# Transform tables of a fused decoder layer: fewer loaded, the rest made by sign copies

## The chip, the cores and the metric

The kernel runs on all eight cores of one Trainium2 chip. Each core takes two of the sixteen sequences (2 x 64 = 128 rows of 512 elements) and computes the whole layer for them; the cores don't exchange anything. The time is device microseconds of the slowest core. The engines of a core are TensorE (PE), VectorE (DVE), ScalarE (ACT), GpSimd (POOL) and SyncE (SP); here SP issues all loads, into one queue.

## The reference

Inputs are x and a context, both (16, 64, 512), float32, and the weights of an attention and of a low-rank-corrected feed-forward. Cut to what matters:

```python
def _L0_attn_ref(x):                          # x: (B, C, L), L = 512
    f = jnp.fft.rfft(xh, axis=-1)
    corr = jnp.fft.irfft(f * jnp.conj(f), n=L, axis=-1)      # autocorrelation of each row
    weights, delay = jax.lax.top_k(corr, 6)
    tmp_corr = jax.nn.softmax(weights, axis=-1)
    # sum over the six lags of tmp_corr * x rolled by the lag
    ...
x = _layernorm(x + _L0_attn_ref(x))
x = _layernorm(x + _L0_xattn_ref(x, ctx, Wq, Wk, Wv, Wo))    # 16 query heads, 4 key heads of 96,
                                                            # keys and values from context and x
x = _layernorm(x + _L0_ffn_ref(x, ...))       # silu(x W1) * (x W3), W2, each plus rank 2
```

## The kernel before

**Transforms as matrix products.** A row of 512 is held transposed, as four chunks of 128 elements on the partitions (`XT`). The first stage never calls an FFT: VectorE folds the chunks (L766 makes sums, L767 differences, tile `FOLD`), and TensorE multiplies them by cosine and sine tables. Frequencies with even number need four 128x128 tables (`FT[:, 0:4]`, loaded as `fwd_even`: cosine, minus sine, and both once more with alternate columns negated), those with odd number three (`FT[:, 4:7]`, `fwd_odd`: cosine, sine, minus sine). Every float32 product is two passes of the array, so the profile counts two MATMULs for each.

**The order of the first stage**, written out by hand on every engine, with semaphores between them:

1. TensorE: seven dummy products of zeros (`keep_busy`, L281), then `even_spectrum` (L230, four products, eight passes) and `odd_spectrum` (L235 to L237).
2. ScalarE squares both spectra (L561, tile `SQ`). TensorE turns the power spectrum into the autocorrelation of lags 0 to 128 with three cosine tables `CT` that lie in `CONSTS` (L294 to L298); the rest follows by symmetry.
3. VectorE: maximum, top six, weights, folded to `WF` (L772 to L787), while TensorE runs ten dummies and seven of the twelve products of the context's keys (`context_keys`, L259), which need `CTX` and the key weights `WK`.
4. TensorE transposes `WF` (`turn_pair`, L242) with the identity `EYE`, which also lies in `CONSTS`; ScalarE (L594) and VectorE (L789) copy the result to `WT`; two more key products; then `WT` goes through the same `even_spectrum` and `odd_spectrum`.
5. VectorE multiplies the two spectra (L797, L800), TensorE transforms back with `IT` (loaded as `inv_even`, four tables, and `inv_odd`, three; L319 to L325), and the result plus x, normalised, feeds the queries (L251) and all that follows.

ScalarE also keeps a copy of the first spectra (`keep_spectrum`, L568 to L574), in the time in which VectorE looks for the six lags.

**Loads.** All are issued by SP in program order (L196 to L221): xT, fwd_even, fwd_odd, consts, ctx, wk, inv_even, inv_odd, wv, b13, wq0 to wq3, wo0 to wo3, then what waits for on-chip work. The tables are laid out by `dft_tables` on the host.

The products of `even_spectrum`, where `im` is the real or imaginary part and `k` the chunk:

```python
for im in range(2):
    for k in range(2):
        ins = pe.matmul(dst[:, im * ROWS:(im + 1) * ROWS], FT[:, 2 * k + im], src[:, k, :], start=k == 0, stop=k == 1)
```

Of the kernel before, what the change touches and what calls it, by code (L numbers as in the profile page):

```python
# [14 lines left out]
P = 128  # L15
# [16 lines left out]
LP = 96  # L32
# [10 lines left out]
def dft_tables():  # L43
# [11 lines left out]
    fwd_even = np.stack([ere, eim, ere * alt, eim * alt], 1)  # L55
    fwd_odd = np.stack([co, so, -so], 1)
# [19 lines left out]
    consts = np.concatenate([ce / D, ci / D, cq / D, np.eye(P), power, np.full((P, 2), -0.5), low], 1)  # L76
    return tuple(a.astype(np.float32) for a in (fwd_even, fwd_odd, inv_even, inv_odd, consts))


def decoder_layer(nc, xT, ctxT, wkT, wvT, wqT, woT, w13, w2T, a13, b13, a2, fwd_even, fwd_odd, inv_even, inv_odd, consts, out):  # L80
    ctx = ExitStack()
    with ctx:
# [29 lines left out]
        IT, CONSTS = sb("IT", [7, P]), sb("CONSTS", [3 * LAGS + P + 7])  # L112
        CT = CONSTS[:, 0:3 * LAGS].rearrange("p (t n) -> p t n", t=3)
        EYE = CONSTS[:, 3 * LAGS:3 * LAGS + P]
        POWER = CONSTS[:, 3 * LAGS + P:3 * LAGS + P + 3]
        MINUS_HALF = CONSTS[:, 3 * LAGS + P + 3:3 * LAGS + P + 4]
        LOW_HI, LOW_LO = (CONSTS[0:LP, 3 * LAGS + P + i:3 * LAGS + P + i + 1] for i in (5, 6))
# [41 lines left out]
        names = ["xT", "ctx", "fwd_even", "fwd_odd", "inv_even", "inv_odd", "consts", "wk", "wv", "bs"]  # L159
# [5 lines left out]
        xs_copied, nyquist_kept, edges_set = sem("xs_copied"), sem("nyquist_kept"), sem("edges_set")  # L165
        lag_exp, sum6, wf_done, wt_ps, wt_act, wt_dve = (
# [25 lines left out]
        def _(sp):  # L192
# [32 lines left out]
        def _(pe):  # L225
            def even_spectrum(dst, src, done):

                for im in range(2):
                    for k in range(2):
                        ins = pe.matmul(dst[:, im * ROWS:(im + 1) * ROWS], FT[:, 2 * k + im], src[:, k, :], start=k == 0, stop=k == 1)  # L230
                ins.then_inc(done, 1)

            def odd_spectrum(dst, src, done):

                pe.matmul(dst[:, 0:2 * ROWS], FT[:, 4], src[:, 2:4, :].rearrange("p k r -> p (k r)"), start=True, stop=False)  # L235
                pe.matmul(dst[:, 0:ROWS], FT[:, 5], src[:, 3, :], start=False, stop=False)
                pe.matmul(dst[:, ROWS:2 * ROWS], FT[:, 6], src[:, 2, :], start=False, stop=True).then_inc(done, 1)  # L237
# [59 lines left out]
            pe.matmul(corr_b[1][:, 0:LAGS], SQ[:, 2, :], CT[:, 2, :], start=True, stop=False)  # L297
            pe.matmul(corr_b[1][:, 0:LAGS], SQ[:, 3, :], CT[:, 2, :], start=False, stop=True).then_inc(corr_ps, 1)  # L298
# [16 lines left out]
            pe.wait_ge(loaded["inv_even"], 16)  # L315
            pe.wait_ge(prods_done, 1)
            for half in range(2):
                for im in range(2):
                    ins = pe.matmul(even_b[:, half * ROWS:(half + 1) * ROWS], IT[:, 2 * half + im], PR[:, 0, im, :], start=im == 0, stop=im == 1)  # L319
            ins.then_inc(inv_ps, 1)  # L320
            pe.wait_ge(loaded["inv_odd"], 16)
            pe.wait_ge(prods_done, 2)
            pe.matmul(odd_b[:, 0:2 * ROWS], IT[:, 4], PR[:, 1].rearrange("p k r -> p (k r)"), start=True, stop=False)
            pe.matmul(odd_b[:, ROWS:2 * ROWS], IT[:, 5], PR[:, 1, 0, :], start=False, stop=False)
            pe.matmul(odd_b[:, 0:ROWS], IT[:, 6], PR[:, 1, 1, :], start=False, stop=True).then_inc(inv_ps, 1)  # L325
# [225 lines left out]
        def _(act):  # L551
# [7 lines left out]
            for part in range(2):  # L559
                act.wait_ge(spec_ps, part + 1)  # L560
# [436 lines left out]
```

## Time and profile before

| | |
|---|---|
| median of 3 runs | 82.15 us (81.8 to 82.25) |
| the profiled execution | 82.14 us, longest span 79.6 us (core 5) |
| spans of the cores | 77.9 to 79.6 us |
| TensorE busy, page of core 0 | 70.9 us, 89% |
| VectorE, ScalarE, POOL | 54%, 48%, 42% |
| read from memory | 13.42 MB, most of it in the first 48 us |
| loads before the key weights end | xT 256, fwd_even 256, fwd_odd 192, consts 261, ctx 256, wk 768 KB |

A span runs from the first to the last instruction of a core; the time of the execution is longer by what lies around it. In a timeline, a line is a group of instructions of one kind: its start, its length, the engine, the source line, the tiles, the count, and in brackets the idle time ahead of it with what ended it. The passes of TensorE overlap, so the length of a group is not count times one pass. "PEld" lines, left out here, are the loads of the stationary operand. The clock of TensorE has two levels, 1.2 and 2.4 GHz; the column for it reads 1.00 here even where the passes take twice as long, so the level is read from the length of equal groups.

### The profile page before, as it was taken

What the parts mean: (1) busy time and instruction counts of PE and PEld (TensorE: products, weight loads), DVE (VectorE), ACT (ScalarE), POOL (GpSimd) and SP (SyncE); (2) the same over time, 40 slices, a digit from 0 to 9 for tenths busy, and PEclk for the clock granted to TensorE, in tenths of its full rate; (3) what the DMA queues carried; (4) which work ended last, traced back from release to release, by engine and by line L of the source; (5) the groups of instructions that cost most, each with busy time, mean ns of one, the idle gap of its engine ahead of it and who ended that gap; (6) DMA issues with size and microseconds to landing.
All of it is one profiled execution on the core that took longest, in us unless ns stands there. A gap on an engine that the chain in (4) does not pass through costs nothing.

```text
span 79.3 us, 1315 instructions; the slowest of 8 cores (77.9 to 79.6 us)
## 1 busy us (share of the span) xinstructions
PE 70.9 (89%) x471; PEld 60.2 (76%) x472; DVE 42.8 (54%) x111; ACT 37.9 (48%) x101; POOL 32.9 (42%) x26
## 2 busy tenths in 40 slices
PE   3979999699899999999998999999999999999600
PEld 1359848678889958999987969888986899996300
DVE  1030079655306700343357997999968753796550
ACT  6101248105029089699889779995001436431000
POOL 7700020033359904920960972999960030400020
PEclk9999999999999999999999999999999999999995
DMA  0899999999999999999999720000000000000003
GB/s 4 270 125 237 302 306 337 322 331 325 297 307 334 316 362 344 295 366 336 236 298 369 327 98 11 0 0 8 0 0 0 0 0 0 0 0 0 0 0 132
DMA packets 3857, 13.88 MB, mean 175 GB/s; under 512 B 908, under 2 KB 1548, under 8 KB 3596
## 3 DMA queue, kind: packets, MB, share of 16 engines
q1 hardware_dynamic: 3708, 13.68, 55.0%
q10 hardware_dynamic: 144, 0.13, 0.5%
q8 instruction: 3, 0.05, 0.3%
q14 instruction: 2, 0.02, 0.1%
HBM read 13.42 MB, written 0.26 MB: 172 GB/s over the span
## 4 chain that ended last, share of the span: by engine, by line
PE 62%; DVE 13%; issue 12%; DMA 5%; ACT 2%; POOL 1%; POOLq 1%; DVEq 1%; SPq 0%
PE bank L251 14%; PE bank L377 11%; PE bank L354 5%; DMA FT<-in_fwd_even 5%; PE bank L230 4%; PE bank L265 3%; PE bank L481 3%; PE bank L372 2%; PE bank L363 2%; PE bank L281 2%; PE bank L319 1%; POOL HS L728 1%; PE bank L259 1%; PE bank L495 1%; PE bank L235 1%
## 5 line engine op out<-in xcount | busy, mean ns | idle before, releaser
L719 POOL TENSOR_TENSOR WOL<-WO,WOH 128x1536 fp32r<-128x1536 f32 x4 | 13.8, 3453 | 10.9 <-ACT WOH L615 10.9
L251 PE MATMUL bank<-XT,WQ 128*128 128x128 f32 x72 | 8.5, 275 | 0.0
L251 PEld LDWEIGHTS bank<-XT,WQ 128*128 128x128 f32 x72 | 8.3, 192 | 0.0
L281 PE MATMUL bank<-BUSY 128*128 128x512 bf16 x23 | 6.9, 455 | 1.3 <-DVE BUSY L762 1.2
L700 POOL TENSOR_TENSOR RSTD<-vh,CONSTS 128x1 f32<-128x1 f32 x3 | 1.7, 558 | 14.0 <-DVE vh L755 11.9
L377 PE MATMUL bank<-WOH,OTH 128*128 128x256 f32 x24 | 6.3, 300 | 0.0
L722 POOL TENSOR_TENSOR W13L<-W,WKVR 128x688 fp32r<-128x688 f32 (+1 forms) x2 | 6.2, 3146 | 0.0
L633 ACT ACTIVATE bank<-bank,nb 128x128 f32<-128x128 f32 x16 | 5.4, 338 | 1.7 <-DVE nb L826 1.6
L615 ACT ACTIVATE WOH<-WO 128x1536 fp32r<-128x1536 f32 x4 | 5.9, 1486 | 0.1
L826 DVE TENSOR_REDUCE nb<-bank 128x4 f32<-128x512 f32 x4 | 2.8, 692 | 5.8 <-PE bank L354 5.8
L377 PE MATMUL bank<-WOL,OTH 128*128 128x256 f32 x24 | 5.9, 280 | 0.0
L281 PEld LDWEIGHTS bank<-BUSY 128*128 128x128 bf16 x24 | 2.5, 110 | 4.2 <-issue 1.4
L377 PE MATMUL bank<-WOH,OTL 128*128 128x256 f32 x24 | 5.4, 285 | 0.0
L354 PE MATMUL bank<-KC,QC 96*128 96x128 f32 x32 | 4.4, 279 | 0.4 <-ACT QC L625 0.3
L377 PEld LDWEIGHTS bank<-WOH,OTH 128*128 128x128 f32 x24 | 4.3, 189 | 0.3 <-issue 0.2
L354 PEld LDWEIGHTS bank<-KC,QC 96*128 96x128 f32 x32 | 3.9, 191 | 0.8 <-issue 0.8
L377 PEld LDWEIGHTS bank<-WOL,OTH 128*128 128x128 f32 x24 | 4.2, 189 | 0.0
L372 PE MATMUL bank<-PT,VB 128*96 128x256 f32 x16 | 4.2, 384 | 0.0
L377 PEld LDWEIGHTS bank<-WOH,OTL 128*128 128x128 f32 x24 | 3.9, 188 | 0.2 <-DVE OTL L866 0.2
L841 DVE COPY PT<-bank 128x512 f32<-128x512 f32 x4 | 2.7, 686 | 2.1 <-PE bank L363 2.0
L666 ACT ACTIVATE XN<-ROWSB,m 128x512 f32<-128x512 f32 x1 | 0.7, 721 | 6.5 <-DVE m L897 6.5
L561 ACT ACTIVATE SQ<-bank 128x256 f32<-128x256 f32 x2 | 0.8, 384 | 6.1 <-PE bank L230 4.7
(179 smaller groups left out, 170.9 us busy)
## 6 DMA issues: line engine op xcount, KB each, us to landing
WQ<-in_wqT SPq DMA_DIRECT2D x4, 768.0 KB, 14.7
WO<-in_woT SPq DMA_DIRECT2D x4, 768.0 KB, 22.4
W<-in_w SPq DMA_DIRECT2D x1, 1376.0 KB, 11.1
A<-in_a SPq DMA_DIRECT2D x1, 1376.0 KB, 12.0
WKV<-in_wkT SPq DMA_DIRECT2D x1, 768.0 KB, 8.6
WKV<-in_wvT SPq DMA_DIRECT2D x1, 768.0 KB, 11.1
W<-in_w2T SPq DMA_DIRECT2D x1, 768.0 KB, 13.0
CONSTS<-in_consts SPq DMA_DIRECT2D x1, 261.0 KB, 6.5
```

Of the source, the lines that this page charges most:

```text
L230: ins = pe.matmul(dst[:, im * ROWS:(im + 1) * ROWS], FT[:, 2 * k + im], src[:, k, :], start=k == 0, stop=k == 1)
L251: ins = pe.matmul(dst[:, m * P:(m + 1) * P], wts[:, k, m * P:(m + 1) * P], act[:, k, :], start=i == 0, stop=i == KD - 1)
L281: pe.matmul(dst[:], BUSY[:, 0:P], BUSY[:], start=True, stop=True)
L354: ins = pe.matmul(s_b[v % 2][:, u * P:(u + 1) * P], q, KC[0:HD, v, 2 * b:2 * b + 2].rearrange("p a b -> p (a b)"), start=True, stop=True)
L372: ins = pe.matmul(pv_b[v][0:HD, b * 2 * P:(b + 1) * 2 * P], VB[:, b, v * HD:(v + 1) * HD], PT[:, v % 2, 2 * b:2 * b + 2, :].rearrange("p a ...
L377: return pe.matmul(wo_acc[n][:, 0:HALF], heads[:, v % 2, m, :], wts[:, v, m, n * HALF:(n + 1) * HALF], start=start, stop=stop)
L615: act.activation(WOH[:, v], WO[:, v], ACT.Copy).then_inc(wo_hi, 1)
L633: ins = act.activation(s_b[v % 2][:, u * P:(u + 1) * P], s_b[v % 2][:, u * P:(u + 1) * P], ACT.Exp, bias=nb[:, v % 2, u:u + 1], accum_out= ...
L719: pool.tensor_tensor(WOL[:, v], WO[:, v], WOH[:, v].bitcast(F32), ALU.subtract).then_inc(wo_lo, 1)
L722: pool.tensor_tensor(W13L[:, q], W13[:, q], W13H[:, q].bitcast(F32), ALU.subtract).then_inc(w13_lo, 1)
L826: dve.tensor_reduce(nb[:, v % 2, :], s_b[v % 2][:].rearrange("p (u k) -> p u k", u=4), AX.X, ALU.max, negate=True).then_inc(max_ready, 1)
L841: dve.tensor_copy(PT[:, v % 2], pt_b[:].rearrange("p (u r) -> p u r", u=4)).then_inc(pt_out, 1)
```

## The change

Before, eighteen tables of about 128 columns are loaded (seven forward, seven inverse, three for the lags, the identity); now nine, and some are shared. `fwd_even` loads two tables instead of four; ScalarE writes the other two by a copy with scale 1 of the even columns and scale -1 of the odd ones. `fwd_odd` loads two instead of three; ScalarE negates the third. `inv_even` and `inv_odd` become one load of three tables; ScalarE makes two by a copy with a sign per partition and one by negation, and the cosine of the odd inverse is the lag table `CQ`. Of the three lag tables, one is now a view of the forward cosines (`CE`), one a VectorE copy of it with one row overwritten (`CI`), and their weights move into the scale of ScalarE's square (`ROOT_WEIGHT`). The identity gets a load of its own. Dummy products between the lags and the keys go from ten to three, nine key products in place of seven stand ahead of L242 and none directly behind it, and `wq0` is loaded ahead of `wv`.

```diff
-    fwd_even = np.stack([ere, eim, ere * alt, eim * alt], 1)
-    fwd_odd = np.stack([co, so, -so], 1)
+    fwd_even = np.stack([ere, eim], 1)
+    fwd_odd = np.stack([co, so], 1)
...
-    inv_even = np.stack([ire, iim, ire * alt[:, None], iim * alt[:, None]], 1) / D
-    inv_odd = np.stack([co.T, so.T, -so.T], 1) * 2.0 / D
+    inverse = np.stack([ire, iim, so.T * 2.0], 1) / D
...
-    consts = np.concatenate([ce / D, ci / D, cq / D, np.eye(P), power, np.full((P, 2), -0.5), low], 1)
+    consts = np.concatenate([co.T * 2.0 / D, np.zeros((P, 1)), power, np.full((P, 1), -0.5), low, alt[:, None]], 1)
...
+        IT, CONSTS, EYE, CI = sb("IT", [6, P]), sb("CONSTS", [LAGS + 7]), sb("EYE", [P])[:], sb("CI", [LAGS])
+        CE, CQ, ODD_COS = FT[:].rearrange("p t n -> p (t n)")[:, 0:LAGS], CONSTS[:, 0:LAGS], CONSTS[:, 0:P]
...
-            load("fwd_even", FT[:, 0:4], fwd_even)
-            load("fwd_odd", FT[:, 4:7], fwd_odd)
+            load("fwd_even", FT[:, 0:2], fwd_even)
+            load("fwd_odd", FT[:, 4:6], fwd_odd)
             load("consts", CONSTS[:], consts)
             load("ctx", CTX[:], ctxT)
+            load("eye", EYE, eye)
             load("wk", WK, wkT)
-            load("inv_even", IT[:, 0:4], inv_even)
-            load("inv_odd", IT[:, 4:7], inv_odd)
+            load("inverse", IT[:, 0:3], inverse)
+            load("wq0", WQ[:, 0], wqT[0])
             load("wv", WV, wvT)
             load("b13", B13[:], b13)
-            for v in range(KV):
+            for v in range(1, KV):
                 load(f"wq{v}", WQ[:, v], wqT[v])
...
                 for im in range(2):
                     for k in range(2):
+                        if k == 1:
+                            pe.wait_ge(turned_even, 2)
                         ins = pe.matmul(dst[:, im * ROWS:(im + 1) * ROWS], FT[:, 2 * k + im], src[:, k, :], start=k == 0, stop=k == 1)
...
                 pe.matmul(dst[:, 0:ROWS], FT[:, 5], src[:, 3, :], start=False, stop=False)
+                pe.wait_ge(turned_odd, 1)
                 pe.matmul(dst[:, ROWS:2 * ROWS], FT[:, 6], src[:, 2, :], start=False, stop=True).then_inc(done, 1)
...
-            pe.wait_ge(loaded["consts"], 16)
-            pe.wait_ge(squared, 1)
-            pe.matmul(corr_b[0][:, 0:LAGS], SQ[:, 0, :], CT[:, 0, :], start=True, stop=False)
-            pe.matmul(corr_b[0][:, 0:LAGS], SQ[:, 1, :], CT[:, 1, :], start=False, stop=True).then_inc(corr_ps, 1)
+            pe.wait_ge(squared, 1)
+            pe.matmul(corr_b[0][:, 0:LAGS], SQ[:, 0, :], CE, start=True, stop=False)
+            pe.wait_ge(ci_turned, 1)
+            pe.matmul(corr_b[0][:, 0:LAGS], SQ[:, 1, :], CI[:], start=False, stop=True).then_inc(corr_ps, 1)
+            pe.wait_ge(loaded["consts"], 16)
             pe.wait_ge(squared, 2)
...
-            keep_busy(turned[0], 10)
+            keep_busy(turned[0], 3)
             pe.wait_ge(loaded["ctx"], 16)
             pe.wait_ge(loaded["wk"], 16)
-            context_keys(range(0, 7))
-
+            context_keys(range(0, 9))
+
+            pe.wait_ge(loaded["eye"], 16)
             for part in range(2):
                 pe.wait_ge(wf_done, part + 1)
                 turn_pair(part, WF, wt_ps, (2 * part, 2 * part + 1))
-            context_keys(range(7, 9))
             pe.wait_ge(wt_act, 1)
...
-            pe.wait_ge(loaded["inv_even"], 16)
+            pe.wait_ge(loaded["inverse"], 16)
+            pe.wait_ge(inverse_turned, 2)
...
-            for part in range(2):
-                act.wait_ge(spec_ps, part + 1)
-                act.activation(SQ[:, 2 * part:2 * part + 2, :], xspec[part][:, 0:HALF].rearrange("p (m r) -> p m r", m=2),
-                               ACT.Square).then_inc(squared, 1)
+            act.wait_ge(loaded["fwd_even"], 16)
+            for j, sign in enumerate((1.0, -1.0)):
+                act.activation(FT[:, 2:4, j::2], FT[:, 0:2, j::2], ACT.Copy, scale=sign).then_inc(turned_even, 1)
+            act.wait_ge(loaded["fwd_odd"], 16)
+            act.activation(FT[:, 6], FT[:, 5], ACT.Copy, scale=-1.0).then_inc(turned_odd, 1)
+            act.wait_ge(weight_set, 2)
+            act.wait_ge(spec_ps, 1)
+            act.activation(SQ[:, 0:2, :], xspec[0][:, 0:HALF].rearrange("p (m r) -> p m r", m=2), ACT.Square, scale=ROOT_WEIGHT[:]).then_inc(squared, 1)
...
             keep_spectrum(1)
+            act.wait_ge(loaded["inverse"], 16)
+            act.activation(IT[:, 4:6], IT[:, 0:2], ACT.Copy, scale=SIGN).then_inc(inverse_turned, 1)
+            act.activation(IT[:, 3], IT[:, 2], ACT.Copy, scale=-1.0).then_inc(inverse_turned, 1)
...
+            pool.memset(ROOT_WEIGHT[:], float((2.0 / D) ** 0.5)).then_inc(weight_set, 1)
+            pool.wait_ge(weight_set, 1)
+            pool.memset(ROOT_WEIGHT[0:1, :], float((1.0 / D) ** 0.5)).then_inc(weight_set, 1)
...
+            dve.wait_ge(loaded["fwd_even"], 16)
+            dve.tensor_copy(CI[:], CE).then_inc(ci_copied, 1)
+            dve.wait_ge(ci_copied, 1)
+            dve.memset(CI[0:1, 1::2], -1.0).then_inc(ci_turned, 1)
```

## Rows read from the trace of the kernel before

**Rows 1.** The spans of the cores: span, mean granted clock.

```profile
core 3: 77.9 us, clock 0.985
...
core 5: 79.6 us, clock 0.990
...
core 7: 79.1 us, clock 0.991
```

**Rows 2.** The chain that ended last, core 5: start us, us, what.

```profile
0.74 0.37 SPq L194
...
1.17 3.75 DMA FT<-in_fwd_even
```

**Rows 3.** Timeline of TensorE, core 5: start us, us, instruction, idle before and releaser.

```profile
1.19 3.17 PE L281 MATMUL bank<-BUSY 128*128 128x512 bf16 x7 [1.19 <-DVE BUSY L762]
5.05 2.05 PE L230 MATMUL bank<-FOLD,FT 128*128 128x128 f32 x8 [0.70 <-DMA FT<-in_fwd_even]
7.03 1.19 PE L235 MATMUL bank<-FOLD,FT 128*128 128x256 f32 x2
...
9.97 0.39 PE L298 MATMUL bank<-CONSTS,SQ 128*128 128x129 f32 x2
...
14.68 0.77 PE L242 MATMUL bank<-CONSTS,WF 128*128 128x128 f32 x4 [0.61 <-DVE WF L785]
...
15.74 1.06 PE L230 MATMUL bank<-WT,FT 128*128 128x128 f32 x8
```

**Rows 4.** Timeline of TensorE, core 7.

```profile
4.37 1.91 PE L230 MATMUL bank<-FOLD,FT 128*128 128x128 f32 x8
6.96 0.67 PE L235 MATMUL bank<-FOLD,FT 128*128 128x256 f32 x2 [0.68 <-DMA FT<-in_fwd_odd]
...
12.54 1.80 PE L259 MATMUL bank<-CTX,WKV 128*128 128x128 f32 x14 [0.51 <-DMA WKV<-in_wkT]
14.21 0.78 PE L242 MATMUL bank<-CONSTS,WF 128*128 128x128 f32 x4
```

**Rows 5.** Timeline of TensorE, core 6.

```profile
4.78 1.79 PE L230 MATMUL bank<-FOLD,FT 128*128 128x128 f32 x8 [0.42 <-DMA FT<-in_fwd_even]
...
6.51 0.67 PE L235 MATMUL bank<-FOLD,FT 128*128 128x256 f32 x2
...
8.42 0.39 PE L298 MATMUL bank<-CONSTS,SQ 128*128 128x129 f32 x2
```

**Rows 6.** Timeline of TensorE, core 3.

```profile
13.03 0.77 PE L242 MATMUL bank<-CONSTS,WF 128*128 128x128 f32 x4 [0.40 <-DVE WF L785]
```

**Rows 7.** Transfers of core 5: destination<-source, queue, count, KB, us from issue to landing.

```profile
WKV<-in_wkT SPq DMA_DIRECT2D x1, 768.0 KB, 8.2
...
XT<-in_xT SPq DMA_DIRECT2D x1, 256.0 KB, 2.8
FT<-in_fwd_even SPq DMA_DIRECT2D x1, 256.0 KB, 3.7
...
FT<-in_fwd_odd SPq DMA_DIRECT2D x1, 192.0 KB, 5.3
```

**Rows 8.** Transfers of core 7.

```profile
WKV<-in_wkT SPq DMA_DIRECT2D x1, 768.0 KB, 9.4
```

**Rows 9.** Timeline of SyncE issues and of ScalarE, core 5.

```profile
1.63 0.42 SPq L194 DMA_DIRECT2D FT<-in_fwd_odd  x1
...
3.04 0.43 SPq L194 DMA_DIRECT2D WKV<-in_wkT  x1
...
10.38 0.28 ACT L569 ACTIVATE XS<-bank 128x128 f32<-128x128 f32 x1
...
10.54 0.30 ACT L570 ACTIVATE XS<-bank 128x128 f32<-128x128 f32 x1
...
15.16 0.39 ACT L594 ACTIVATE WT<-bank 128x256 f32<-128x256 f32 x1 [1.11 <-PE bank L242]
```

**Rows 10.** Stretch 10.00 to 14.70, core 5: busy by engine, clock, DMA share, GB/s.

```profile
10.00:14.70 4.70, 4.09 (x29) 2.80 (x27) 3.96 (x12) 2.71 (x11) 0.45 (x2) 1.00 1.01 313
```

More of the change, by code:

```diff
@@ L75, in dft_tables, with decoder_layer @@
     low[4 * R:LR, 1] = 0.5 * P / D
-    consts = np.concatenate([ce / D, ci / D, cq / D, np.eye(P), power, np.full((P, 2), -0.5), low], 1)
-    return tuple(a.astype(np.float32) for a in (fwd_even, fwd_odd, inv_even, inv_odd, consts))
-def decoder_layer(nc, xT, ctxT, wkT, wvT, wqT, woT, w13, w2T, a13, b13, a2, fwd_even, fwd_odd, inv_even, inv_odd, consts, out):
+    consts = np.concatenate([co.T * 2.0 / D, np.zeros((P, 1)), power, np.full((P, 1), -0.5), low, alt[:, None]], 1)
+    return tuple(a.astype(np.float32) for a in (fwd_even, fwd_odd, inverse, consts, np.eye(P)))
+def decoder_layer(nc, xT, ctxT, wkT, wvT, wqT, woT, w13, w2T, a13, b13, a2, fwd_even, fwd_odd, inverse, consts, eye, out):
     ctx = ExitStack()
@@ L111, in decoder_layer @@
         XT, ROWSB, CTX = sb("XT", [KD, ROWS]), sb("ROWSB", [D]), sb("CTX", [KD, ROWS])
[L112 to L117, printed above, removed]
+        IT, CONSTS, EYE, CI = sb("IT", [6, P]), sb("CONSTS", [LAGS + 7]), sb("EYE", [P])[:], sb("CI", [LAGS])
+        CE, CQ, ODD_COS = FT[:].rearrange("p t n -> p (t n)")[:, 0:LAGS], CONSTS[:, 0:LAGS], CONSTS[:, 0:P]
+        POWER, MINUS_HALF = CONSTS[:, LAGS:LAGS + 3], CONSTS[:, LAGS + 3:LAGS + 4]
+        LOW_HI, LOW_LO = (CONSTS[0:LP, LAGS + i:LAGS + i + 1] for i in (4, 5))
+        SIGN, ROOT_WEIGHT = CONSTS[:, LAGS + 6:LAGS + 7], sb("ROOT_WEIGHT", [1])
         WK, WV = WKV[:, 0], WKV[:, 1]
@@ L318, in _ @@
                 for im in range(2):
-                    ins = pe.matmul(even_b[:, half * ROWS:(half + 1) * ROWS], IT[:, 2 * half + im], PR[:, 0, im, :], start=im == 0, stop=im == 1)
+                    ins = pe.matmul(even_b[:, half * ROWS:(half + 1) * ROWS], IT[:, 4 * half + im], PR[:, 0, im, :], start=im == 0, stop=im == 1)
             ins.then_inc(inv_ps, 1)
-            pe.wait_ge(loaded["inv_odd"], 16)
             pe.wait_ge(prods_done, 2)
-            pe.matmul(odd_b[:, 0:2 * ROWS], IT[:, 4], PR[:, 1].rearrange("p k r -> p (k r)"), start=True, stop=False)
-            pe.matmul(odd_b[:, ROWS:2 * ROWS], IT[:, 5], PR[:, 1, 0, :], start=False, stop=False)
-            pe.matmul(odd_b[:, 0:ROWS], IT[:, 6], PR[:, 1, 1, :], start=False, stop=True).then_inc(inv_ps, 1)
+            pe.matmul(odd_b[:, 0:2 * ROWS], ODD_COS, PR[:, 1].rearrange("p k r -> p (k r)"), start=True, stop=False)
+            pe.matmul(odd_b[:, ROWS:2 * ROWS], IT[:, 2], PR[:, 1, 0, :], start=False, stop=False)
+            pe.matmul(odd_b[:, 0:ROWS], IT[:, 3], PR[:, 1, 1, :], start=False, stop=True).then_inc(inv_ps, 1)
             def variance(part):
@@ L973, in _kernel_inputs @@
     d["a2"] = a2.reshape(R, 4, FQ)
-    d["fwd_even"], d["fwd_odd"], d["inv_even"], d["inv_odd"], d["consts"] = dft_tables()
+    d["fwd_even"], d["fwd_odd"], d["inverse"], d["consts"], d["eye"] = dft_tables()
     maps = []
@@ L980, in _kernel_inputs @@
     return maps
-ORDER = ["xT", "ctxT", "wkT", "wvT", "wqT", "woT", "w13", "w2T", "a13", "b13", "a2", "fwd_even", "fwd_odd", "inv_even", "inv_odd", "consts"]
+ORDER = ["xT", "ctxT", "wkT", "wvT", "wqT", "woT", "w13", "w2T", "a13", "b13", "a2", "fwd_even", "fwd_odd", "inverse", "consts", "eye"]
 def kernel(**inputs):
```

16 lines of the change are left out of this document (7 added, 9 removed).

## The prediction

> **What bounds the kernel now.** I read four views in this order. First the spans of the eight cores, because the time is that of the slowest: 79.6 us on core 5, 77.9 on core 3, 79.1 on core 7 [rows 1]. The profiled execution took 82.14 us, so 2.54 us lie outside the longest span; its median beside it is 82.15, so the sum made against this execution needs no correction.
>
> Second, the chain that ended last: on core 5 it begins with the transfer of the even table [rows 2]. TensorE's timeline shows what follows: even spectrum at 5.05, odd spectrum at 7.03, the last lag product at 9.97 [rows 3]; then the VectorE chain to the folded lag weights, and L242, the first transposition, at 14.68 [rows 3].
>
> Third, the same point on other cores: L242 starts at 14.21 on core 7 and at 13.03 on core 3 [rows 4, 6]. Span minus this start is 64.9 on cores 5, 3 and 7 alike (79.6 - 14.68, 77.9 - 13.03, 79.1 - 14.21). Everything behind L242 is therefore one chain of compute of fixed length, even where it begins 1.65 us earlier, and no later load has yet been its bound. What the change is worth is by how much the *latest* core's L242 moves.
>
> Fourth, why L242 differs among cores. On core 5 the eight passes of L230 at 5.05 take 2.05 us; the same eight at 15.74 take 1.06 [rows 3]. That is the granted clock at 1.2 against 2.4 GHz, and core 5 keeps the low level through L235 (1.19 us for two) and gets the high one only about L298 (9.97). Core 7, whose L230 followed its dummy matmuls without a gap at 4.37, has the high level at L235 (0.67); core 6, with L230 at 4.78, too [rows 4, 5]. From the start of L235 to the end of L298 core 5 needs 3.33 us (7.03 to 10.36), core 6 only 2.30 (6.51 to 8.81). So core 5 is late for two reasons: its even table came late, and the gap that this left (dummies end at 4.36) cost it the clock. Core 7 is late for a third: it waits 0.68 us for the odd table and later 0.51 us for the key weights; its L242 follows L259 with no idle between [rows 4].
>
> **The change part by part, core 5.** *Even table halved.* XT lands 2.8 us after its issue at 0.74 (3.54), the even table of 256 KB 3.7 after 1.17 (4.87) [rows 2, 7]: 1.33 us for its bytes; on core 7 it is there by 4.37, when L230 begins [rows 4]. Half the bytes: nothing saved at worst (4.87), half of 1.33 at best (4.20). I take 4.3, near the good end, since packets are half as long. TensorE then starts at 4.40 in place of 5.05: 0.65 us.
>
> The Trainium skill, "DMA: Bandwidth & Descriptors", Anatomy of one DMA, puts a transfer at about 2.0 us fixed plus bytes over 436 GB/s, so most of a small transfer doesn't shrink with its bytes. By that, an estimate from the page, 128 KB less saves 0.30 us and TensorE starts at 4.75. XT's 2.8 us for 256 KB agrees with it within 0.2.
>
> *Sign copies, added.* Two ScalarE copies of 128 elements each must end before the second product of L230. Copies of that size take 0.28 us, 0.16 apart [rows 9]: done at 4.3 + 0.06 + 0.16 + 0.28 = 4.80, seen at 4.85. Meanwhile TensorE has the first product (2 of 8 passes at the low clock, 0.25 each, 4.40 to 4.90). The wait is hidden but for the restart of the weight load behind it: 0.1 us taken, 0 to 0.4 as bounds (0.4 if the stride of two halves ScalarE's rate). Even spectrum ends 4.40 + 1.98 + 0.1 = 6.48 (7.03 - 5.05 = 1.98). The third sign copy (odd table) runs under L235 and L236. The square waits behind it in ScalarE's order, but its product is due only after the odd spectrum: 0.28 us, hidden.
>
> *Odd table, 64 KB less, 128 KB less ahead of it.* It landed at 6.93 (1.63 + 5.3) [rows 7, 9]; 192 KB less on 192 + 256 KB that took 3.4 us could give 1.4; zero is the other end. 6.2 taken, hence no wait at 6.48, and none is counted for the constants behind it, now 68 KB in place of 261.
>
> *Clock.* The gap after the dummies is 4.36 to 4.40 plus the short wait: less than the 0.42 us that core 6 had without losing the high level. So L235 to L298 costs 2.30, not 3.33, and the lag products end at 6.48 + 2.30 = 8.78, not 10.36: 1.58 us earlier. From there to L242 the unchanged chain took 14.68 - 10.36 = 4.32. L242 on core 5: 13.10. The extra VectorE copy and memset for the lag table (some 0.3 us at 4.4) run in its idle time before the lag products.
>
> *Key weights and the dummies, core 7.* This becomes the last wait. Seven of ten dummies go, nine key products in place of seven stand ahead of L242. The load of the key weights landed at 3.04 + 9.4 = 12.44 on core 7 and 11.24 on core 5 [rows 7 to 9]. Bytes ahead and in it fall from 1,989 to 1,668 KB (even 128, odd 64, constants 193 less; the identity, now its own 64 KB, and its issue of 0.43 us come ahead): 321 KB at 313 GB/s [rows 10] are 1.04 us. Bounds: zero if the slow stretch of the queue is not made of bytes, 2 if it vanishes. Core 7: landed 11.4, products from 11.5. Fourteen passes took 14.21 - 12.54 = 1.67 there [rows 4], 0.12 each, so 18 take 2.05 or so: L242 at 13.5, though core 7's lag chain (6.28 + 2.30 + 4.33 = 12.9) would let it start earlier. So 0.6 us of what the compute gives is returned to this load.
>
> *Moved key products.* L259's two products left the place behind the transpositions. There TensorE now waits for ScalarE's copy (L594, 15.16 to 15.55) [rows 9]; L230 began at 15.74 anyway: 0 to 0.1 us, taken as 0.
>
> *Inverse tables.* Their copies (256 and 128 elements, some 0.6 us with a scale from memory) fall in ScalarE's 1.11 us of idle before L594 [rows 9]. The table follows the key weights with its 192 KB, 0.6 us at 313 GB/s: 12.0 on core 7. That idle begins on core 5 at 14.05, 0.63 ahead of L242, so at 12.9 on a core whose L242 is at 13.5: nothing is counted; uncovered it would cost its 0.6 us. *Query weights first:* they are read at 21, far behind their landing either way; the value weights move back 768 - 577 = 191 KB, 0.6 us, and POOL, which rounds them only after the products, doesn't see it. The two memsets on POOL end before 1.5 us.
>
> **Sum.** Latest L242: 13.5 on a core like core 7, against 14.68. 13.5 + 64.9 = 78.4 us of span, + 2.54 = **80.9 us**, 1.2 less than 82.14. Under 0.4 us (0.5%) couldn't be told from no change.
>
> **The rivals.**
> *One core stays at the low clock.* For it speak core 5 itself and that the gap's length is a matter of 0.1 us; against it cores 6 and 7. Core 5 then: 6.48 + 3.33 + 4.32 = 14.13, span 79.0, time 81.6. Chance 0.23, 81.3 to 81.7.
> *The copies come too late, no gain.* The even table lands at 4.87, the copies end at 5.4, the even spectrum at 5.4 + 1.5 = 6.9, low clock: L242 at 14.55, time 82.0. For it: the table's landing has a fixed part, and a wait now stands where eight passes ran without one. Against it: core 7's table, there by 4.37 with all its bytes. Chance 0.12, 81.75 to 82.5.
> *The clock falls back: slower.* With seven dummies gone TensorE is idle from about 9.5 (8.8 plus three dummies at half of the 0.45 us that each took at the low level) to 10.3 or, as on core 7, to 11.5, where it was idle 0.5 before. If the clock drops to 1.2 GHz there, the transposition (+0.5), the even spectrum of L230 (+0.99: 2.05 against 1.06) and part of the odd spectrum and inverse (0.2 to 0.9) get slower: 80.9 + 1.7 to 2.4 = 82.6 to 83.3. It makes the kernel slower once it costs over 1.65 us on the last core. Against it: nine products in a row follow, and no gap in the rows lost the clock once it was granted. Chance 0.10.
> The Trainium skill, "TensorE: Matmul & The Clock Gate", HAM oscillation, says that a wait for a transfer between bursts can put the array back at half rate so that the next burst starts slow; the trace of before shows no such fall between 10 and 74 us.
> *The load is faster than I think*: without the key weights' wait, core 5 or a core like it sets the end at 13.0 or earlier: 80.4, or 80.0. Chance 0.05.
> My forecast has 0.50, its own range 80.5 to 81.2.
>
> **How the numbers follow.** 80.9 is the likeliest case's. From 80.2 (half of the fast case left out) to 81.9 (the low clock on one core, and the start of "no gain") lies some 0.82. Faster by over 0.5% (below 81.74): 0.50 + 0.23 + 0.05 = 0.78; within 0.5%: 0.12; slower: 0.10.
>
> **What would show it.** Right: L230 begins by 4.5 on every core with an idle of at most 0.2 inside it; L235 at about 6.3 to 6.5 in 0.67 us, not 1.19; L298 ends by 8.9; the last core's L242 stands right behind L259, which waits for the key weights' DMA; span minus L242 stays 64.9. Wrong: an L235 at 1.19 us anywhere (low clock), L230 idle for the sign copies over 0.4, L230 after L242 taking 2 us (clock fell), or a tail other than 64.9 (a later load or the inverse copies now wait).

## The result: 0.65% slower, and the profile after

Over 22 runs of each the changed kernel took 82.9 us in the median (81.81 to 91.45), the kernel before 82.1 (81.17 to 83.18). The ratio of the compared runs is 1.0065 [1.0035, 1.0095]. The bare medians stand in the ratio 1.0097: the compared runs leave out executions far above the fastest or with one half of the chip longer than the other, and here some of those left out, the profiled one among them, owe their length to what is described below, so 0.65% is rather a lower figure for the loss. The forecast was 80.9 us, range 80.2 to 81.9: a miss, and on the other side of zero.

The profiled execution took 83.83 us. Its longest span is 81.4 us, so 2.43 lie outside. The spans of the cores after (span, mean granted clock), to be held against [rows 1]:

```profile
core 0: 80.9 us, clock 0.978
core 1: 78.3 us, clock 0.999
...
core 4: 81.4 us, clock 0.947
core 5: 77.7 us, clock 0.983
core 6: 79.3 us, clock 0.994
```

Core 5, the last before, is now the first, 1.9 us shorter. Cores 0 and 4 are the last, and TensorE's timeline of core 0 (start, length, instruction, idle ahead and its releaser) says why:

```profile
4.75 1.61 PE L227 MATMUL bank<-FOLD,FT 128*128 128x128 f32 x8 [0.39 <-DVE FOLD L777]
6.20 0.60 PE L232 MATMUL bank<-FOLD,FT 128*128 128x256 f32 x2
...
8.10 0.39 PE L297 MATMUL bank<-CONSTS,SQ 128*128 128x129 f32 x2
8.32 0.81 PE L279 MATMUL bank<-BUSY 128*128 128x512 bf16 x3
12.47 3.87 PE L257 MATMUL bank<-CTX,WKV 128*128 128x128 f32 x18 [3.34 <-DMA WKV<-in_wkT]
16.18 0.60 PE L240 MATMUL bank<-EYE,WF 128*128 128x128 f32 x4
17.04 1.16 PE L227 MATMUL bank<-WT,FT 128*128 128x128 f32 x8 [0.26 <-ACT WT L602]
```

Up to the lag products nothing is lost: they end at 8.49 (8.78 forecast), though L227 began at 4.75 in place of 4.40. (L227, L232, L240, L257, L279 and L297 are L230, L235, L242, L259, L281 and L298 of before.) Then three dummies last 0.81 us, TensorE stands idle for 3.34 us until the key weights land, and the eighteen key passes take 3.87 us. On core 5 the same eighteen take 2.25 behind an idle of 1.14 (its timeline):

```profile
4.15 1.91 PE L227 MATMUL bank<-FOLD,FT 128*128 128x128 f32 x8
5.95 1.14 PE L232 MATMUL bank<-FOLD,FT 128*128 128x256 f32 x2
...
8.39 0.39 PE L297 MATMUL bank<-CONSTS,SQ 128*128 128x129 f32 x2
8.62 0.81 PE L279 MATMUL bank<-BUSY 128*128 128x512 bf16 x3
10.56 2.25 PE L257 MATMUL bank<-CTX,WKV 128*128 128x128 f32 x18 [1.14 <-DMA WKV<-in_wkT]
12.98 0.68 PE L240 MATMUL bank<-EYE,WF 128*128 128x128 f32 x4 [0.17 <-DVE WF L800]
```

The stretches of core 0 (from:to, length, busy of PE, PEld, DVE, ACT, POOL with counts, then granted clock, DMA share, GB/s) show the clock itself:

```profile
6.00:8.50 2.50, 2.40 (x19) 2.10 (x18) 0.00 (x0) 1.62 (x6) 0.00 (x0) 1.00 1.03 262
9.20:12.40 3.20, 0.00 (x0) 0.00 (x0) 2.97 (x9) 1.60 (x6) 0.00 (x0) 1.00 1.03 319
12.60:15.90 3.30, 3.30 (x16) 3.30 (x17) 0.28 (x1) 0.71 (x2) 0.00 (x0) 0.50 0.94 305
16.00:20.00 4.00, 3.42 (x26) 2.96 (x26) 2.06 (x4) 0.80 (x2) 0.62 (x2) 1.00 1.02 335
```

The third value from the right, the granted clock, reads 1.00, 1.00, 0.50, 1.00: TensorE worked at 2.4 GHz, had no work in the second stretch, and did the key products at 1.2 GHz, all but the first tenth of a microsecond. Here the column does show the low level; before, in the first microseconds, only the lengths did. On core 4 it lasts longer still, through the transposition (1.06 us, 0.60 at the high level) and part of the even spectrum of `WT` (1.66 against 1.16):

```profile
8.40 0.81 PE L279 MATMUL bank<-BUSY 128*128 128x512 bf16 x3
11.97 4.18 PE L257 MATMUL bank<-CTX,WKV 128*128 128x128 f32 x18 [2.76 <-DMA WKV<-in_wkT]
15.95 1.06 PE L240 MATMUL bank<-EYE,WF 128*128 128x128 f32 x4
17.06 1.66 PE L227 MATMUL bank<-WT,FT 128*128 128x128 f32 x8
```

All eight cores of that execution, from their timelines (us):

| core | L227 starts | lag products end | idle ahead of the keys | keys last | L240 starts | span minus L240 |
|---|---|---|---|---|---|---|
| 0 | 4.75 | 8.49 | 3.34 | **3.87** | 16.18 | 64.72 |
| 1 | 4.15 | 8.63 | 2.19 | 2.25 | 13.55 | 64.75 |
| 2 | 4.15 | 8.69 | 2.16 | **3.87** | 15.21 | 64.69 |
| 3 | 4.30 | 8.29 | 2.88 | **3.69** | 15.34 | 64.76 |
| 4 | 4.21 | 8.57 | 2.76 | **4.18** | 15.95 | 65.45 |
| 5 | 4.15 | 8.78 | 1.14 | 2.25 | 12.98 | 64.72 |
| 6 | 4.86 | 10.31 | none | 2.17 | 14.52 | 64.78 |
| 7 | 4.81 | 8.38 | 2.69 | **3.80** | 15.34 | 64.76 |

Five of eight cores lost the clock. By the same column it fell on cores 3, 4 and 7 while TensorE was still idle (at 11.4, 11.3 and 11.5 us), on cores 0 and 2 just after the first key product had begun (at 12.55 and 11.7). Core 6 is one that got it late in the first place (L232 1.06 us, lag products not done before 10.31), as core 5 was before [rows 3]. Cores 1 and 2 differ by 0.03 us of idle and by 1.6 us of keys.

The profile is one execution, but the mean granted clock of every core is on record for each. With ten dummies (the first experiment below) none of 48 is under 0.979. In the changed kernel 55 of 152 do, in every one of nineteen executions (three others, of 89 to 91 us, had two cores of a die at a mean of 0.80 to 0.83 and aren't counted).

On the chain of waits of core 0 the load of the key weights stands for 11% of the span. Its two rows there (start, us, what):

```profile
3.52 8.81 DMA WKV<-in_wkT
...
12.47 3.87 PE bank L257 x18
```

The loads before the key weights' end are 321 KB shorter than before, yet they land at 12.33 here (3.52 + 8.81), and in the mean of the eight cores at 11.36 against 11.55 in the profile before.

### The profile page after: what moved, and what is told of

Same layout as the page of the kernel before. It is cut to its first block, busy times and chain, and to the rows that moved or that the text cites. A ratio compares the mean times of both kernels' runs of the same rounds, so it can differ in the third digit from the quotient of the medians.

```text
span 80.9 us, 1312 instructions; the slowest of 8 cores (77.7 to 81.4 us)
## 1 busy us (share of the span) xinstructions
PE 69.6 (86%) x465; PEld 59.7 (74%) x465; DVE 42.9 (53%) x113; ACT 39.5 (49%) x106; POOL 33.0 (41%) x28
## 4 chain that ended last, share of the span: by engine, by line
PE 46%; DVE 18%; issue 14%; DMA 11%; SPq 3%; ACT 3%; POOL 1%; POOLq 1%; DVEq 1%
PE bank L249 14%; DMA WKV<-in_wkT 11%; PE bank L257 5%; PE bank L353 5%; DVE OTL L881 4%; PE bank L263 3%; PE bank L480 3%; SPq L188 3%; DVE PT L856 2%; DVE OTH L872 2%; DVE OTL L879 2%; PE bank L279 2%; PE bank L376 2%; PE bank L227 1%; PE bank L319 1%
## 5 line engine op out<-in xcount | busy, mean ns | idle before, releaser
L257 PE MATMUL bank<-CTX,WKV 128*128 128x128 f32 x24 | 4.9, 374 | 3.3 <-DMA WKV<-in_wkT 3.3
L257 PEld LDWEIGHTS bank<-CTX,WKV 128*128 128x128 f32 x24 | 4.5, 286 | 3.8 <-issue 3.8
L279 PE MATMUL bank<-BUSY 128*128 128x512 bf16 x17 | 5.7, 483 | 1.2 <-DVE BUSY L773 1.2
L279 PEld LDWEIGHTS bank<-BUSY 128*128 128x128 bf16 x17 | 1.8, 115 | 3.3 <-issue 1.4
```

Of the source, the lines that this page charges most:

```text
L257: ins = pe.matmul(kproj[:, m * P:(m + 1) * P], WK[:, j, m * P:(m + 1) * P], CTX[:, j, :], start=j == 0, stop=j == KD - 1)
L279: pe.matmul(dst[:], BUSY[:, 0:P], BUSY[:], start=True, stop=True)
```

## The experiments

Theory A: the idle left by the seven removed dummies costs TensorE its clock, and that costs more than the tables give. Rivals: B, the nine key products in place of seven ahead of the transposition; C, the key weights' landing alone, with or without a clock; D, `wq0` ahead of `wv`. In the expectations of the first three runs the letters are older: there B is the load (C here), and C is that the sign copies delay the start. Every run below computes the whole layer. Each ratio is against the kernel before, run beside it on the same chip.

**Ten dummies again.** The changed kernel with one number put back.

```diff
-            keep_busy(turned[0], 3)
+            keep_busy(turned[0], 10)
```

> The changed kernel with ten dummy products in place of three between the lag products and the key products; nothing else. Theory A (the clock): in the changed kernel TensorE idles 1.1 to 3.3 us for the key weights, on five of eight cores of the profiled execution the clock then drops to 1.2 GHz, and the nine key products take 3.7 to 4.2 us in place of 2.2. With ten dummies (2.3 us) the idle shrinks to 0 to 1.7 us and no core shows slow key products: L257 x18 about 2.2 us everywhere, last L240 at about 14.0 to 14.5, time 81.0 to 81.8, ratio to before 0.985 to 0.996. Theory B (the load): what costs is that the key weights land no earlier and nine products stand behind them; the dummies change nothing but the clock of a few products and the time stays at about 82.7, ratio above 1.0. Theory C (the sign copies delay the start): no effect, ratio about 1.006.

Measured: 80.46 us (before 82.05), ratio 0.9825 [0.9755, 0.9894], somewhat better than the 0.985 to 0.996 expected; spans 77.3 to 79.5, no core at the low clock behind the dummies. Core 1, whose key weights are late too:

```profile
8.63 2.32 PE L279 MATMUL bank<-BUSY 128*128 128x512 bf16 x10
12.66 2.25 PE L257 MATMUL bank<-CTX,WKV 128*128 128x128 f32 x18 [1.71 <-DMA WKV<-in_wkT]
14.74 0.60 PE L240 MATMUL bank<-EYE,WF 128*128 128x128 f32 x4
```

The keys wait for their load until 12.66, later than on core 0 of the changed kernel, and take 2.25 us in place of 3.87. This one number turns 0.65% slower into 1.75% faster. C, lateness without a clock that falls, doesn't explain it: the load is later on this core than on core 0 after, and its L240 starts 1.44 us earlier (16.18 - 14.74). Delay by the sign copies is out too: they are in both kernels.

**TensorE's order wholly as before.** Ten dummies, and two key products back behind the transposition.

```diff
-            keep_busy(turned[0], 3)
+            keep_busy(turned[0], 10)
...
-            context_keys(range(0, 9))
+            context_keys(range(0, 7))
...
+            context_keys(range(7, 9))
             pe.wait_ge(wt_act, 1)
```

> The changed kernel with TensorE's order of before: ten dummies, seven key products ahead of the transposition and two behind it. All that is left of the change is tables, sign copies and load order. Theory A: clock holds, and two products fewer (0.45 us) stand behind the key weights, so 0.3 to 0.4 us better than the kernel with ten dummies and nine products: ratio 0.98 to 0.99. If the tables are worth nothing because the key weights' landing does not move: ratio 0.995 to 1.0. Theory C (sign copies cost): ratio above 1.0.

Measured: 79.66 us, 0.9778 [0.9692, 0.9863]; spans 77.0 to 77.8, L240 at 12.28 to 13.08. What is left of the change here is the tables (and `wq0` first, below), so these are worth 2.2% (1 to 2% was expected). The point estimate is 0.5 point below ten_dummies, but the intervals overlap.

**The same seven dummies out of the kernel before.**

```diff
-            keep_busy(turned[0], 10)
+            keep_busy(turned[0], 3)
```

> The kernel before with three dummies in place of ten; all tables loaded as before. Theory A: the dummies alone held the clock over the wait for the key weights. On cores that got the high level early the idle before L259 grows by 1.6 us to about 2.1 (as on core 7), and some of them fall to 1.2 GHz: L259 x14 at about 3 us, ratio 1.00 to 1.01. On cores that get the high level only at 9.5 to 10 nothing happens. Theory B: no change at all, because the key weights end the wait either way: ratio 1.000.

Measured: 82.49 us, 0.9977 [0.9918, 1.0035]. The fall is there, on two cores of eight, 0 and 4. Core 0 of this run:

```profile
8.74 0.81 PE L281 MATMUL bank<-BUSY 128*128 128x512 bf16 x3
11.59 2.98 PE L259 MATMUL bank<-CTX,WKV 128*128 128x128 f32 x14 [2.04 <-DMA WKV<-in_wkT]
14.37 1.06 PE L242 MATMUL bank<-CONSTS,WF 128*128 128x128 f32 x4
```

Fourteen passes in 2.98 us, 1.80 in [rows 4]. On both cores the first key products still ran at 2.4 GHz, and the clock fell 0.4 and 0.8 us into them; part of the price so stands behind the start of the transposition: span minus L242 is 65.2 and 65.8 us there, 64.9 to 65.1 on the others. The other six cores' idle was only 0.16 to 1.66 us. The two that fell have spans of 79.6 and 79.7 us, and cores 2 and 3, which got the clock late at first, 79.6 and 79.5: the loss only draws level with what bounds this kernel anyway. So the removal alone is not measurable in the kernel before. Together with the new tables, which bring more cores to the load early, it costs.

**Query weights first, alone, in the kernel before.**

```diff
+            load("wq0", WQ[:, 0], wqT[0])
             load("wv", WV, wvT)
             load("b13", B13[:], b13)
-            for v in range(KV):
+            for v in range(1, KV):
```

> The kernel before with the first query weights loaded ahead of the value weights; nothing else. Expected by every theory: no effect, ratio 0.997 to 1.003, since the query weights are read at 21 us and the value weights at 19 us (POOL) and 28 us. If the value weights' later landing (2.5 us, about 18.6) held POOL's rounding, L708 would begin by their landing and the time would still not move.

Measured: 82.08 us, 0.9954 [0.9876, 1.0032], no difference that could be told. The value weights land at 17.6, some 2 us later, and nobody sees it: POOL starts the first rounding of them at 19.48, released by VectorE (L801). D is out.

**Six dummies.** As the first experiment with 6 in place of 10.

```diff
-            keep_busy(turned[0], 3)
+            keep_busy(turned[0], 6)
```

> The changed kernel with six dummies in place of three (ten gave 0.9825, three gave 1.0065 against the kernel before). Theory A (the clock falls in the idle ahead of the key products): six dummies shorten the idle by 0.7 us; some cores still fall, fewer than with three: ratio between, 0.985 to 1.0, and at most two cores of the profile with L257 x18 over 3 us. If the idle alone mattered and not the clock, three, six and ten would give the same time, since the key weights end the wait in all three.

This version, the first two with the key weights' load in halves and the first run of the even table loaded whole were on another chip, where a third clock level (shown at the end) made cores 4 to 7 longer by some 2 us in nearly every execution. The slowest core says little there, so I compare the mean span of cores 0 to 3 over all executions, with its standard error: before 79.13 +- 0.10 (17 runs), this one 78.07 +- 0.06 (8). That level reached cores 0 to 3 as well, for 3 to 4 us on some of them in three of the four profiles there, so these means hold up to 0.8 us of it on a core. The changed kernel itself was not run on this chip. I had expected one or two cores to fall; in the profile none did, and none of the 32 mean clocks of cores 0 to 3 is below 0.975. Core 3:

```profile
7.63 1.46 PE L279 MATMUL bank<-BUSY 128*128 128x512 bf16 x6
10.88 2.25 PE L257 MATMUL bank<-CTX,WKV 128*128 128x128 f32 x18 [1.79 <-DMA WKV<-in_wkT]
12.97 0.60 PE L240 MATMUL bank<-EYE,WF 128*128 128x128 f32 x4
```

Three dummies more than in the changed kernel (0.65 us) were enough in this one profile, with 1.79 us of idle left. Nothing is said by that of a chip or a run in which the load comes later.

**Work in place of dummies: the key weights in two loads.** Still three dummies; the key products are put in an order in which the first six use the first half of the chunks, so they can start when that has landed.

```diff
-            load("wk", WK, wkT)
+            load("wk", WK[:, 0:2], wkT[:, 0:2])
+            load("wk2", WK[:, 2:4], wkT[:, 2:4])
...
-                    m, j = divmod(i, KD)
-                    ins = pe.matmul(kproj[:, m * P:(m + 1) * P], WK[:, j, m * P:(m + 1) * P], CTX[:, j, :], start=j == 0, stop=j == KD - 1)
+                    half, i6 = divmod(i, 2 * CH)
+                    m, j = i6 // 2, 2 * half + i6 % 2
+                    ins = pe.matmul(kproj[:, m * P:(m + 1) * P], WK[:, j, m * P:(m + 1) * P], CTX[:, j, :], start=i == 0, stop=i == CH * KD - 1)
...
-            context_keys(range(0, 9))
+            context_keys(range(0, 6))
+            pe.wait_ge(loaded["wk2"], 16)
+            context_keys(range(6, 9))
```

> The changed kernel, three dummies, nothing added to the idle but work: the key weights come as two loads of half the chunks, and the first six key products use the first half. Theory A: the idle ends about 1.2 us earlier (half of 768 KB at 313 GB/s), so the clock falls on few cores or none, and only three products stand behind the last half: L240 at 12.5 to 13.5, ratio 0.975 to 0.985. If the clock still falls on some cores, 0.985 to 1.0.

Measured: cores 0 to 3 77.76 +- 0.08 us, 1.4 less than before on the same cores, with no dummy put back and no fall in the profile. Core 1:

```profile
7.92 0.81 PE L281 MATMUL bank<-BUSY 128*128 128x512 bf16 x3
9.60 2.38 PE L259 MATMUL bank<-CTX,WKV 128*128 128x128 f32 x18 [0.87 <-DMA WKV<-in_wkT]
12.29 0.68 PE L241 MATMUL bank<-EYE,WF 128*128 128x128 f32 x4 [0.31 <-DVE WF L804]
```

The idle ahead of the keys is 0.87 here (none to 1.57 on the eight cores), and the transposition now waits for VectorE's weights, not for the load, on six of them. So it is the idle, not the number of dummies, that A needs, as far as one profile shows it: in the executions without one a fall can't be told from the third level.

**Split load, six dummies, seven products ahead of the transposition.** The edit above, with `keep_busy(turned[0], 6)`, `context_keys(range(6, 7))` behind the wait and `context_keys(range(7, 9))` behind the transposition.

> Halved load of the key weights, six dummies, seven products ahead of the transpositions and two behind, as TensorE had before the change. The key weights should then no longer end the wait on any core; the lag chain on VectorE does: L240 has idle before it, waiting for L800, and starts 4.2 us after the last lag product. Expected 79.2 to 79.7 us, ratio 0.965 to 0.975; if the key weights were not the bound in the kernel with TensorE's order of before (0.978), the same 0.978.

Measured: cores 0 to 3 77.77 +- 0.09 us. On every core L241 waits for VectorE (0.57 to 1.35 us): the load of the key weights has left the path. On a chip without the third level:

> Halved load of the key weights and six dummies, beside the two above. On another chip its L240 had 0.3 to 1.35 us of idle ahead on every core, so the lag chain bound it: if that is worth something beside the kernel with TensorE's order of before, ratio 0.970 to 0.976 and the mean span 0.1 to 0.3 us shorter; if the cores that came last there were already bound by the lag chain, the same ratio.

79.98 us (before 82.03), 0.9762 [0.9709, 0.9816]. The mean span of all cores is 77.43 +- 0.06 us, against 77.52 +- 0.02 of the version with ten dummies and one load, run beside it. That is 0.1 us shorter, and the ratio at the upper end of the 0.970 to 0.976 expected can't be told from the other's 0.9782. Core 0 of that run:

```profile
8.63 1.46 PE L281 MATMUL bank<-BUSY 128*128 128x512 bf16 x6
9.93 1.72 PE L259 MATMUL bank<-CTX,WKV 128*128 128x128 f32 x14
...
13.00 0.68 PE L241 MATMUL bank<-EYE,WF 128*128 128x128 f32 x4 [1.35 <-DVE WF L805]
```

**Even table loaded whole.** The version with TensorE's order as before, with all four even tables loaded and no sign copies for them: what halving this one table is worth.

```diff
-    fwd_even = np.stack([ere, eim], 1)
+    fwd_even = np.stack([ere, eim, ere * alt, eim * alt], 1)
...
-            load("fwd_even", FT[:, 0:2], fwd_even)
+            load("fwd_even", FT[:, 0:4], fwd_even)
...
-                        if k == 1:
-                            pe.wait_ge(turned_even, 2)
...
-            for j, sign in enumerate((1.0, -1.0)):
-                act.activation(FT[:, 2:4, j::2], FT[:, 0:2, j::2], ACT.Copy, scale=sign).then_inc(turned_even, 1)
```

> The kernel with TensorE's order of before and the new tables (0.978), but the even table loaded whole (256 KB), with no sign copies and no wait for them. It prices the even table alone. By the working of the forecast TensorE starts at 4.9 in place of 4.2 to 4.4, on some cores the clock then rises only at 9 to 10 us, and the last L240 is 0.7 to 1.5 us later: ratio 0.985 to 0.997. If the sign copies cost what the bytes save: 0.978.

On the chip with the third level: 0.995 [0.9838, 1.0063], cores 0 to 3 78.31 +- 0.06, too wide to tell. Beside the version that it is to be compared with, on a chip without that level:

> The even table loaded whole and no sign copies of it, beside the kernel above: the mean span of undisturbed cores should be 0.5 to 0.9 us longer (TensorE starts 0.4 to 0.5 us later, and the odd table comes later), ratio 0.985 to 0.992. If the even table's halving is worth nothing, equal spans.

> The same kernel as the one with TensorE's order of before and the new tables, now beside the two below on one chip: ratio 0.975 to 0.983, spans of undisturbed cores 77.5 on the mean.

Measured, on one chip: table whole 81.26 us, 0.9861 [0.9806, 0.9916]; halved 80.13 us, 0.9782 [0.9724, 0.9840]. These intervals overlap, but the mean spans don't: 78.00 +- 0.03 us whole, 77.52 +- 0.02 halved, 0.48 apart (0.5 to 0.9 was expected). In the profile with the table whole, cores 5 and 6 start late and get the clock late. Core 6:

```profile
4.91 2.04 PE L225 MATMUL bank<-FOLD,FT 128*128 128x128 f32 x8 [0.56 <-DMA FT<-in_fwd_even]
6.75 1.06 PE L230 MATMUL bank<-FOLD,FT 128*128 128x256 f32 x2
...
10.22 2.33 PE L277 MATMUL bank<-BUSY 128*128 128x512 bf16 x10
12.39 1.72 PE L255 MATMUL bank<-CTX,WKV 128*128 128x128 f32 x14
14.60 0.68 PE L238 MATMUL bank<-EYE,WF 128*128 128x128 f32 x4 [0.48 <-DVE WF L796]
```

It is [rows 3] over again: table late, clock late, transposition at 14.60. With the table halved the latest transposition stood at 13.04, on core 2, behind an idle of 1.15 us for the key weights.

So the halved even table is worth about 0.8 of the 2.2%, by the point estimates; the rest of the change's loads the other 1.4. Part of it may be a clock that comes late less often: over all profiles the first product of the odd spectrum, L235 before, took 1.0 us or more on 12 of 40 cores with the even table whole and on 5 of 72 with it halved.

**Three dummies, but seven products ahead of the transposition.** The fourth corner: A says most of the loss stays, B says that it goes.

```diff
-            context_keys(range(0, 9))
+            context_keys(range(0, 7))
...
+            context_keys(range(7, 9))
             pe.wait_ge(wt_act, 1)
```

> The changed kernel with its three dummies, but seven key products ahead of the transpositions and two behind, as before the change. With the changed kernel (3 dummies, 9 products: 1.0065), ten dummies and 9 (0.9825) and ten and 7 (0.978) it completes a square. Theory A (the clock): the dummies decide, so this kernel still has cores on which L257 runs at 1.2 GHz (x14 at about 3 us), and is only 0.3 to 0.8 us faster than the changed kernel: ratio 0.995 to 1.005. If the two moved products were the cause: ratio 0.98 like the kernels with ten dummies.

Measured: 81.72 us, 0.9959 [0.9912, 1.0005]. Cores 0, 2 and 6 fell, all three only after the key products had begun. On core 0 that was 1.5 us into them: its first fourteen passes look almost whole, and the transposition and the spectrum behind it pay (span minus L240 is 66.3 us, 64.7 to 64.8 on the cores that kept the clock). Cores 0 and 2:

```profile
11.06 2.00 PE L257 MATMUL bank<-CTX,WKV 128*128 128x128 f32 x14 [2.20 <-DMA WKV<-in_wkT]
12.86 1.06 PE L240 MATMUL bank<-EYE,WF 128*128 128x128 f32 x4
...
7.77 0.81 PE L279 MATMUL bank<-BUSY 128*128 128x512 bf16 x3
11.41 2.89 PE L257 MATMUL bank<-CTX,WKV 128*128 128x128 f32 x14 [2.83 <-DMA WKV<-in_wkT]
14.09 1.06 PE L240 MATMUL bank<-EYE,WF 128*128 128x128 f32 x4
```

Over all thirteen executions 41 of 104 mean granted clocks are below 0.979, and none of 96 in the two runs with ten dummies and seven products.

| ratio to before | nine products ahead | seven ahead |
|---|---|---|
| three dummies | 1.0065 (the change) | 0.9959 |
| ten dummies | 0.9825 | 0.9778, 0.9782 |

Down a column the dummies are worth 2.4 and 1.8 points; along a row the two products are worth 1.1 and 0.5. The entries come from different series of runs, so the smaller steps are uncertain by about as much as they are. A is the main cause. B adds to it with three dummies, where the two intervals don't touch; with ten they overlap, and it isn't shown. That two more products ahead of the transposition are slow ones when the clock is down would explain a larger step with three dummies, but the difference between the two steps is not shown either.

## Why the prediction was wrong

**What failed.** The step is the one under *Key weights and the dummies*: "so 18 take 2.05 or so: L242 at 13.5". It took the price of a key pass from [rows 4], where ten dummies stand ahead and the idle is 0.51 us, and applied it behind the idle of about 2 us that the same change leaves. Measured: 3.69 to 4.18 us on five cores of eight, 2.17 to 2.25 on three. The working of the miss on core 4, the longest: the keys start at 11.97, not 11.5 (0.47); from there to the transposition 3.98 us, not 2.0 (1.98); the tail is 65.45, not 64.9 (0.55); the sum, 3.0, is 81.4 - 78.4. On core 0: 12.47 against 11.5 (0.97) and 3.71 against 2.0 (1.71) give 16.18 - 13.5.

This was the rival "the clock falls back", with its mechanism and 82.6 to 83.3 us. That 82.9 lies inside is in part luck: the profiled execution took 83.83, above the range, as the clock's 2.5 us on core 4 (1.98 + 0.55) had the load's 0.47 beside them, which the rival doesn't count, and the median is lower because the fall differs from one execution to the next. What was wrong is its chance of 0.10. The argument against it was that "no gap in the rows lost the clock once it was granted", but those rows hold no gap as long as the one that the change makes; a row with 0.5 us of idle can't bound one of 2. The bound from the other side was at hand: equal passes at the low level cost twice as much, and that rival would decide the sign. Its price was also put in the wrong place: in the profile of the changed kernel the transposition and the spectrum behind it paid only on core 4; the key products themselves paid first. The rule that I cited, the Trainium skill, "TensorE: Matmul & The Clock Gate", HAM oscillation, names this pattern, a wait for a transfer and then a burst that starts at half rate. The trace agrees on cores 3, 4 and 7, where the column reads 0.50 before the first key product; on cores 0 and 2 the burst began at 2.4 GHz and fell to half within 0.2 us.

**What was mis-sized.** The key weights were to land 1.04 us earlier. In the mean of the eight cores they landed at 11.2 to 11.55 in three profiles with the old tables and at 10.53 to 11.36 in six with the new ones: about 0.5 us (11.3 against 10.8), and in the profile of the changed kernel only 0.2 (11.36 against 11.55). The bytes went (321 KB of them), the time only in part. The queue's throughput on core 0, forty slices of 2.02 us:

```profile
GB/s 10 223 117 255 269 336 315 301 337 331 325 325 337 348 337 349 310 254 327 285 262 201 196 80 0 0 0 8 0 0 0 0 0 0 0 0 0 0 0 130
```

The third slice, 4.0 to 6.1 us, moves 117 GB/s between 223 and 255; before it reads 125. More than half a slice of full throughput is lost in both kernels, behind about as many transfers, not behind as many bytes: on cores 0, 3 and 5 some 680 to 770 KB had moved before, 470 to 550 after, and the first three transfers are 704 and 512 KB. If that is so, fewer bytes ahead of the hole are no gain for what lies behind it. A second candidate is the identity's own load: it puts the issue of the key weights at 3.52 in place of 3.05. Neither was tested; which of them took the missing 0.5 us stays open.

**What held.** The even table landed at 3.96 to 4.24 in the mean of the cores in nine profiles with the halved table, at 4.53 to 4.67 in five with the whole one: some 0.5 us, for which I took 0.57. By the Trainium skill's sum, "DMA: Bandwidth & Descriptors", Anatomy of one DMA, it would be 0.30, an estimate; that section is on transfers issued by GpSimd and these are issued by SyncE, and the measurement decides. L227 starts at 4.15 to 4.30 on five cores (4.40 forecast). The ones at 4.75 to 4.86 are cores 0, 6 and 7. Core 6, with a gap of 0.49 us, got the clock late, the case given 0.23; cores 0 and 7, with 0.39 and 0.45, didn't. But the reading behind that case, that the gap after the dummies cost core 5 the clock, is not what the rows show: before the change core 3 had 1.07 us of gap and ran L230 in 1.13 us, the high level, and in the changed kernel core 5 had no gap and L232 still took 1.14. What decides when the clock first rises stays open. The sign copies are hardly a wait: on core 0 the two take 0.53 us together from 4.47, and TensorE's row shows no idle inside L227; on core 7 one weight load waits 0.20 us for them, inside the bounds of 0 to 0.4. Each takes 0.31 us (0.30 to 0.32), as the copy of 128 elements without a stride beside it (L562, 0.31); the stride of two did not halve ScalarE's rate. The lag products end at 8.29 to 8.78 on seven cores (8.78 forecast). The span minus L240 is 64.7 to 64.8 on seven (64.9). The copies of the inverse tables (L586 0.51 us, L587 0.29) fall into ScalarE's idle time, and `wq0` first is nothing. The tables do make the kernel faster, and by more than the 1.2 us forecast: 2.2%, some 1.8 us, once TensorE's order is left alone (79.66 and 80.13 us).

## What to carry over

Dummy matmuls ahead of a load are part of the schedule of that load. When a change lets the compute arrive earlier, the wait for the same load gets longer, so it needs more cover, not less; price the work behind a longer idle from rows at the low clock unless a row with an idle as long shows otherwise. Work can stand in for dummies: with the key weights loaded in two halves, real products filled part of the idle and three dummies were enough in that profile (cores 0 to 3 77.76 us; six dummies and one load 78.07). With six dummies as well the load was off the path, at 0.9762 [0.9709, 0.9816], the fastest point estimate here, though not apart from 0.9782 [0.9724, 0.9840] with ten dummies and one load.

## What the runs showed of the hardware

- *The same idle, two outcomes.* The clock fell at or behind idles of 2.04, 2.11, 2.16, 2.20, 2.31 and 2.69 to 3.34 us, and stayed up behind 2.12, 2.19 and 2.28 us. Idle time alone doesn't tell the one from the other; what else does stays open. The changed kernel scatters accordingly: 81.81 to 84.0 us in nineteen of its runs.
- *The fall can come when the work is back.* Of the ten falls in these profiles three came in the idle (0.2 to 0.7 us before the next product) and seven after it, 0.1 to 1.5 us into the key products. A burst whose first passes are at full rate has not shown that the clock will hold.
- *A third level.* On the other chip the granted clock of the cores of the second die read 0.81 for some 15 us (on core 6 below from 29 to 44 us), 1.00 ahead of it and behind it up to the last microseconds, and the part from the transposition on took 66.5 to 67.0 us in place of 64.8. Core 6 with six dummies, stretches:

```profile
30.00:44.00 14.00, 13.89 (x95) 13.28 (x94) 5.78 (x12) 10.26 (x31) 6.45 (x3) 0.81 0.99 292
45.00:60.00 15.00, 14.71 (x110) 12.96 (x109) 13.14 (x36) 9.02 (x22) 11.56 (x4) 1.00 0.01 2
```

- *A scale from memory isn't free.* ScalarE's two squares of 256 elements on core 0, the first with its scale in a tile, the second without: 0.47 against 0.38 us. The Trainium skill, "ScalarE: Activation LUTs", gives some 93 ns for each such operand, and the trace agrees.

```profile
6.46 0.47 ACT L565 ACTIVATE SQ<-bank,ROOT_WEIGHT 128x256 f32<-128x256 f32 x1 [0.55 <-PE bank L227]
7.28 0.38 ACT L567 ACTIVATE SQ<-bank 128x256 f32<-128x256 f32 x1 [0.34 <-PE bank L235]
```
